# Graph layer two's last rows: squares and scaling moved to ScalarE on centred sums, one power moved on GpSimd

## The edit

First, POOL raises the variances of tiles 2 and 3 of the first feed-forward layer (`ln2b`) behind chunk 13 instead of chunk 15, and PE starts the first hidden layer of these tiles one step earlier in its weave (position 4 instead of 5). Second, POOL subtracts from tiles 0 to 2 of the rows `x2` their mean, and DVE adds the features to these centred rows. Since the features are normalised rows, whose mean is zero, the sums `x3` of tiles 0 to 2 have mean zero too: their variance is the mean of their squares, which ACT takes with `Square` and an accumulator, and their layer norm is a scaled copy, which ACT also makes. DVE keeps the statistics of tile 3 alone. POOL adds the means back to `x3` behind its last power. Third, ACT's Gelu table is loaded behind the two high parts of the turned rows instead of ahead of them.

```diff
@@ -91,6 +91,7 @@
 LG_BACK = [2, 4]
 TILE_BANK = [4, 0, 2, 0]
 LAST_BANK = 3
+CENTRED = 3
 KQ_BANK = [5, 4]
 PV2_BANK = [0, 0, 1, 6]
 ATTENDED = [0, 1, 3, 4, 2, 5, 6, 7, 8, 9]
@@ -169,6 +170,7 @@
         h_lo = sb("h_lo", [P, KT, 512], F32R)
         xbo = sb("xbo", [P, T, D])
         x1 = sb("x1", [P, T, D])
+        xc = x1
         x2 = sb("x2", [P, T, D])
         x3 = sb("x3", [P, T, D])
         xf = sb("xf", [P, T, D])
@@ -204,6 +206,7 @@
         w01 = sb("w01", [P, T, 2])
         oh = sb("oh", [P, T, E])
         ss = sb("ss", [P, T, 2])
+        x3_ss = sb("x3_ss", [P, CENTRED])
         rs = sb("rs", [P, T, 2])
         prec = sb("prec", [P, T])
         warm = sb("warm", [P, 1])
@@ -274,7 +277,7 @@
             h_lo_s y_mm acc_tr lg1_mm lg1_d lg1_tanh gate1 w_tr w_st wb_mm wb_made
             part_made acc_made fin_tr out_made power_in power_out split w1_made chain_v pool_chain
             zeroed zeroed_k zeroed_w wg_made wg1_made bd_hi bd_made ld_bd lg1_copied lg1_tr
-            fs_made lg0_copied lg0_tr warmed w_hi_a xbo_made centre_made wkq_mm wkq_made
+            fs_made centred x3_ss x3_whole lg0_copied lg0_tr warmed w_hi_a xbo_made centre_made wkq_mm wkq_made
             tops_read own_made""".split()
         S = {n: sem(n) for n in names}
         ld_adj = [sem(f"ld_adj{t}") for t in range(T)]
@@ -520,11 +523,11 @@
             then(nc.gpsimd.tensor_scalar(wg1_st[:, 0:E], l_("wg1"), 1.0, 0.0, ALU.mult, ALU.add))
             nc.gpsimd.tensor_tensor(wg1_st[:, E:2 * E], l_("wg1"), wg1_st[:, 0:E], ALU.subtract)\
                 .then_inc(S["wg1_made"], 1)
-            for c in range(WD_CHUNKS, 16):
+            for c in range(WD_CHUNKS, 14):
                 split(c)
             power("ln2b")
             pool.wait_ge(S["ln2"], 4)
-            for c in range(16, 21):
+            for c in range(14, 21):
                 split(c)
             power("f0")
             split(21)
@@ -533,6 +536,14 @@
             norms(0)
             split(23)
             norms(1)
+
+            def centred_rows(t):
+                pool.wait_ge(S["power_in"], POWER_NO[f"f{t}"] + 1)
+                nc.gpsimd.tensor_scalar(xc[:, t, :], x2[:, t, :], mv[:, t, 0:1], None, ALU.subtract)\
+                    .then_inc(S["centred"], 1)
+
+            for t in range(CENTRED):
+                centred_rows(t)
             norms(2)
             power("f2")
             power("f3")
@@ -540,6 +551,10 @@
             power("ln4a")
             power("ln4b")
             power("ln4c")
+            pool.wait_ge(S["ln4"], CENTRED)
+            for t in range(CENTRED):
+                nc.gpsimd.tensor_scalar(x3[:, t, :], x3[:, t, :], mv[:, t, 0:1], None, ALU.add)\
+                    .then_inc(S["x3_whole"], 1)
             for e in range(1, E - 2):
                 add_part(e)
 
@@ -765,11 +780,32 @@
             keys_normed(3)
             for i in ATTENDED[3:]:
                 attend(i)
+            def last_squares(t):
+                act.wait_ge(S["x3_made"], t + 1)
+                nc.scalar.activation(squares[:, t, :], x3[:, t, :], ACT.Square, scale=D ** -0.5,
+                                     accum_out=x3_ss[:, t:t + 1]).then_inc(S["x3_ss"], 1)
+
+            def last_rows_normed(t):
+                name = "ln4b" if t == 2 else "ln4a"
+                act.wait_ge(S["power_out"], POWER_NO[name] + 1)
+                at = POWER[name][0] + t % 2
+                nc.scalar.activation(xn[:, t, :], x3[:, t, :], ACT.Copy, scale=root[:, at:at + 1])\
+                    .then_inc(S["ln4"], 1)
+
+            def last_rows_high(i):
+                act.wait_ge(S["xT4_tr"], i + 1)
+                nc.scalar.copy(xT_hi[:, half_cols(i)], ps[:, 4 + i, 0:2 * P]).then_inc(S["xT4_hi"], 1)
+
+            last_squares(0)
+            last_squares(1)
+            last_squares(2)
+            last_rows_normed(0)
+            last_rows_normed(1)
+            last_rows_normed(2)
+            last_rows_high(0)
+            last_rows_high(1)
             act.wait_ge(S["warmed"], 3)
             nc.scalar.activation(warm[:, :], warm[:, :], ACT.Gelu).then_inc(S["warmed"], 1)
-            for i in range(2):
-                act.wait_ge(S["xT4_tr"], i + 1)
-                nc.scalar.copy(xT_hi[:, half_cols(i)], ps[:, 4 + i, 0:2 * P]).then_inc(S["xT4_hi"], 1)
 
             def logits1_copy():
                 act.wait_ge(S["lg1_mm"], 1)
@@ -1075,8 +1111,12 @@
             def kept(t):
 
                 dve.wait_ge(S["fr"], t + 1)
+                whole = x2
+                if t < CENTRED:
+                    dve.wait_ge(S["centred"], t + 1)
+                    whole = xc
                 nc.vector.scalar_tensor_tensor(out=xf[:, t, :], in0=f_sb[:, t, 0:D], scalar=0.5,
-                                               in1=x2[:, t, :], op0=ALU.mult, op1=ALU.add).then_inc(S["fs_made"], 1)
+                                               in1=whole[:, t, :], op0=ALU.mult, op1=ALU.add).then_inc(S["fs_made"], 1)
 
             def rows_statistics(t):
                 statistics(x2, [t])
@@ -1120,7 +1160,7 @@
             kept(2)
             kept(3)
 
-            def last_rows(i, tiles, bank, name):
+            def last_rows(i, tiles, bank):
 
                 w = len(tiles)
                 dve.wait_ge(S["pv2"], i + 1)
@@ -1131,22 +1171,28 @@
                     nc.vector.scalar_tensor_tensor(out=x3[:, t, :], in0=a[:, k, 0:D], scalar=rec[:, t:t + 1],
                                                    in1=xf[:, t, :], op0=ALU.mult, op1=ALU.add)\
                         .then_inc(S["x3_made"], 1)
-                for t in tiles:
-                    dve.wait_ge(S["x3_made"], t + 1)
-                    statistics(x3, [t])
-                variances(tiles, name)
-
-            last_rows(0, [0, 1], 0, "ln4a")
-            last_rows(1, [2], 1, "ln4b")
-            scaled(x3, xn, [0, 1], "ln4a", S["ln4"])
-            last_rows(2, [3], 6, "ln4c")
+
+            def last_variances(a, b, name):
+                dve.wait_ge(S["x3_ss"], b)
+                at = POWER[name][0]
+                nc.vector.tensor_scalar(base[:, at:at + b - a], x3_ss[:, a:b], LN_EPS, None, ALU.add)\
+                    .then_inc(S["power_in"], 1)
+
             def last_rows_low(i):
                 dve.wait_ge(S["xT4_hi"], i + 1)
                 nc.vector.tensor_tensor(xT_lo[:, half_cols(i)], ps[:, 4 + i, 0:2 * P], xT_hi[:, half_cols(i)],
                                         ALU.subtract).then_inc(S["xT4_lo"], 1)
 
+            last_rows(0, [0, 1], 0)
+            last_rows(1, [2], 1)
+            last_variances(0, 2, "ln4a")
+            last_rows(2, [3], 6)
+            last_variances(2, 3, "ln4b")
+            dve.wait_ge(S["x3_made"], T)
+            statistics(x3, [3])
+            variances([3], "ln4c")
             last_rows_low(0)
-            scaled(x3, xn, [2], "ln4b", S["ln4"])
+            dve.wait_ge(S["ln4"], CENTRED)
             scaled(x3, xn, [3], "ln4c", S["ln4"])
             last_rows_low(1)
 
@@ -1219,6 +1265,7 @@
                 return gate[:, t, last_e:E]
 
             dve.wait_ge(S["gate1"], 1)
+            dve.wait_ge(S["x3_whole"], CENTRED)
             for t in (2, 3):
                 last = rows_added(t, last_weight(t), r_("b2"))
             then(last)
@@ -1634,7 +1681,7 @@
                 weighted_values(1, 1, n)
             experts_by_part(0, 0, [(0, outputs_back, 1), (1, logits, 0), (1, attended_back, 1), (2, project_out, 1),
                                    (2, logits_back, 0)])
-            experts_tile(1, [(2, rows_back, 1), (5, first_hidden, 1)])
+            experts_tile(1, [(2, rows_back, 1), (4, first_hidden, 1)])
             experts_by_part(2, 1, [(1, features_back, 0), (2, keys_queries, 0), (2, logits, 1), (3, features_back, 1),
                                    (3, logits_back, 1)])
             experts_tile(3, [(0, keys_queries, 1), (2, keys_back, 0)])
```

## The computation

```python
def _layernorm(x, axis=-1, eps=1e-05):
    m = jnp.mean(x, axis=axis, keepdims=True)
    v = jnp.var(x, axis=axis, keepdims=True)
    return (x - m) / jnp.sqrt(v + eps)
...
    att = jax.nn.softmax(jnp.where(adj > 0, Kn @ Qn.T, NEG), axis=1)
    prop_fea = att @ features
    return (1.0 - KEEP_RATIO) * prop_fea + KEEP_RATIO * features     # KEEP_RATIO = 0.5
...
    x = x + _L0_gnn_ref(_layernorm(x, axis=-1), ...)
    x = x + _L0_ffn_ref(_layernorm(x, axis=-1)[None], ...)[0]
    x = x + _L1_gnn_ref(_layernorm(x, axis=-1), adj, L1_gnn_Wq, L1_gnn_Wk)
    x = x + _L1_ffn_ref(_layernorm(x, axis=-1)[None], ...)[0]
```

## Baseline

| what | value |
|---|---|
| time, median of 3 runs | 158.14 us (158.0 to 159.84) |
| the profiled execution's own time, and its span in the profile | 157.13 us, 155.3 us |
| PE busy, share of the span | 146.4 us, 94% |
| DVE, ACT and POOL busy | 117.4, 95.4 and 85.4 us |
| mean granted clock of TensorE | 0.999 |
| POOL's power of tiles 0 and 1 behind graph layer two | from 98.62 us, 0.70 us |
| ACT's high part of turned tiles 0 and 1 | from 100.66 us, 0.37 us |
| two transposes on PE that wait for nothing (L1395) | 0.38 us |

### One profiled run, no edit

How to read it: one execution, slowest core, us unless ns; L and a number is a source line. 1 busy time by engine, 2 the same in 40 slices (tenths; PEclk the granted TensorE clock), 3 DMA queues, 4 the chain that set the end, 5 groups by cost and what they waited for, 6 DMA issues and landing times.

```text
span 155.3 us, 2671 instructions
## 1 busy us (share of the span) xinstructions
PE 146.4 (94%) x854; PEld 109.3 (70%) x854; DVE 117.4 (76%) x339; ACT 95.4 (61%) x187; POOL 85.4 (55%) x120
## 2 busy tenths in 40 slices
PE   7898899899999999998999999879999999999991
PEld 2256576456686678786878988567888888888890
DVE  3779799666664289399959962946998999998973
ACT  3267668355789967069444367319894966876900
POOL 8879999979996999999547070310000033213030
PEclk9999999999999999999999999999999999999999
DMA  4997658998001984000000000000000000000002
GB/s 175 326 279 181 154 110 321 326 226 285 25 0 19 319 241 171 0 0 0 6 0 0 0 0 4 0 0 0 0 2 4 2 0 0 0 0 0 4 0 68
DMA packets 6925, 12.61 MB, mean 81 GB/s; under 512 B 1088, under 2 KB 1984, under 8 KB 6848
## 3 DMA queue, kind: packets, MB, share of 16 engines
q1 hardware_dynamic: 6224, 11.86, 25.4%
q0 software_dynamic: 288, 0.30, 0.9%
q10 hardware_dynamic: 400, 0.30, 0.7%
HBM read 10.22 MB, written 0.26 MB: 67 GB/s over the span
## 4 chain that ended last, share of the span: by engine, by line
PE 63%; POOL 11%; DVE 11%; ACT 5%; DMA 4%; issue 4%; POOLq 1%; DVEq 0%; ACTq 0%
PE ps L1258 59%; POOL w_lo L451 2%; DMA q_st<-h_lo 2%; POOL w_lo L450 2%; DMA x_sb<-in_x 2%; DVE xn L858 2%; POOL w_hi L447 2%; POOL root L439 2%; DVE stats L839 2%; POOL k_st L450 1%; ACT big L793 1%; PE ps L1324 1%; ACT part L612 1%; POOL k_st L451 1%; DVE w_hi L1164 1%
## 5 line engine op out<-in xcount | busy, mean ns | idle before, releaser
L473 POOL TENSOR_TENSOR o_sb<-o_sb,part 128x512 f32<-128x512 f32 x5 | 6.9, 1382 | 40.4 <-DVE part L1205 34.3
L890 DVE CUSTOM_DVE_ANT_0 ps<-ps,mask 128x512 f32<-128x512 f32 x32 | 22.0, 704 | 5.6 <-PE ps L1258 5.4
L793 ACT ACTIVATE big<-ps,early_sb 128x512 f32<-128x512 f32 x32 | 20.8, 684 | 8.4 <-PE ps L1258 8.3
L591 ACT ACTIVATE big<-ps 128x1024 f32<-128x1024 f32 x16 | 16.4, 1027 | 6.0 <-PE ps L1258 5.7
L1258 PE MATMUL ps<-q_st,k_st 128*128 128x256 f32 x64 | 18.3, 374 | 0.0
L1258 PE MATMUL ps<-k_st,q_st 96*128 96x512 f32 x32 | 13.9, 456 | 1.2 <-DVE mx L890 0.9
L1258 PE MATMUL ps<-maskT,identb 128*128 128x512 bf16 (+3 forms) x42 | 15.0, 357 | 0.0
L1258 PE MATMUL ps<-w_hi,h_hi 128*128 128x512 f32 (+1 forms) x36 | 14.1, 392 | 0.0
L1164 DVE TENSOR_TENSOR h_lo<-big,h_hi 128x512 fp32r<-128x512 f32 x16 | 12.6, 811 | 1.3 <-ACT h_hi L801 1.0
L1258 PE MATMUL ps<-w_lo,h_hi 128*128 128x512 f32 (+1 forms) x36 | 13.2, 368 | 0.0
L1258 PEld LDWEIGHTS ps<-q_st,k_st 128*128 128x128 f32 x64 | 12.5, 195 | 0.8
(11 more groups left out here) (261 smaller groups left out, 401.9 us busy)
## 6 DMA issues: line engine op xcount, KB each, us to landing
w_raw<-in_chunks SPq DMA_DIRECT2D x12, 256.0 KB, 6.9
adj_sb<-in_adj SPq DMA_DIRECT2D x4, 256.0 KB, 4.6
k_raw<-in_chunks SPq DMA_DIRECT2D x4, 256.0 KB, 3.5
big<-in_chunks SPq DMA_DIRECT2D x4, 256.0 KB, 3.4
late_sb<-in_late SPq DMA_DIRECT2D x1, 988.5 KB, 7.4
sel<-late_sb SPq DMA_DIRECT2D x1, 512.0 KB, 10.4
q_raw<-in_chunks SPq DMA_DIRECT2D x2, 256.0 KB, 4.8
early_sb<-in_early SPq DMA_DIRECT2D x1, 387.0 KB, 3.3
```

Source lines behind the costliest of these rows:

```text
L473: nc.gpsimd.tensor_tensor(acc[:, :], acc[:, :], part[:, e % 2, :], ALU.add).then_inc(S["acc_made"], 1)
L591: nc.scalar.activation(big[:, 2 * h:2 * h + 2, :], ps[:, b:b + 2, :], ACT.Exp, scale=DH ** -0.5)\
L793: nc.scalar.activation(whole[:, c, :], ps[:, (c + 1) % 4, :], ACT.Gelu, bias=e_("fb1", i, E * KT)).then_inc(S["h_act"], 1)
L890: nc.vector.tensor_tensor_reduce(out=ps[:, n % 2, :], in0=ps[:, n % 2, :], in1=mask[:, t, :], scale=1.0, scalar=-3e38, op0=ALU.add, op1=AL ...
```

## On the chip

The kernel now needs 1.0% less time.

The changed kernel takes 155.69 us (median of 4 runs, 155.41 to 156.5), against 158.07 us of the kernel before in the same comparison (4 runs, 157.13 to 159.84). The ratio is 0.9895, 95% interval 0.9858 to 0.9932: faster by about 1%. Runs in which the chip granted a lower clock are in the medians, but not in the ratios.

A forecast was written before the change was run, and what follows sets the result against it. PE was taken to bound the kernel, losing time only where the next operand is late. The sum was 158.14 - 0.8 - 0.65 + 0.1 = 156.8 us, with a range from 156.0 to 158.0 us.

The forecast's parts named there:

- POOL's late power: POOL's power for tiles 2 and 3 could start about 2 us earlier, saving about 0.2 us at PE's two transposes.
- The hidden layer one step earlier: PE's 0.58 us wait for ACT's hidden layer should go; with the transposes' wait, 0.8 us in all.
- The rows behind graph layer two: Two DVE waits of 0.33 us, before scaling tiles 0 and 1 and before the low part, should go: 0.65 us.
- the first power: Behind graph layer two, the first power was to start hardly earlier, since DVE now adds tile 2 ahead of it.
- The table load: Its 1.28 us fills ACT's idle 1.23 us ahead of the first Gelu, 0.1 to 0.3 us late; counted 0.1 us.
- The way to the other side: DVE sets graph layer two's end; table load and POOL's work delay the experts 0.9 us: 158.4 us, no chance given.
- the first gain: The 0.8 us expected from the earlier power and earlier hidden layer, ahead of the end of graph layer two.

## Review

### Why the prediction was right

I predicted 156.8 us, from 156.0 to 158.0 us, a gain of 1.35 us. The ratio of 0.9895 is a gain of 1.7 us (1.1 to 2.2 us) on 158.07 us, which gives 156.4 us; the median itself, 155.69 us, lies 0.3 us below my range. The main cause is the one forecast, in two parts that add up. PE lost time at two places, and both waits were shortened: in the traces the stretch from the attended rows to the end of the second graph layer fell from 37.90 to 36.97 us, and the rows behind that layer from 7.25 to 6.61 us. With the first part alone, the earlier power and hidden layer, the kernel had the same 36.97 us and took 156.44 us, against 157.60 us of the kernel before beside it. With the second part alone, the squares and copies on ACT behind the second graph layer, it had the 6.62 us; its time, 157.18 us against 157.60 us, is too uncertain to show 0.63 us by itself.

- **POOL's late power: right mechanism, too small a size.** I took 0.2 us, since the two transposes of PE behind it lasted 0.59 us against 0.38 us. With the power moved alone the stretch was 0.43 us shorter. I had counted only the stretched length of the transposes. They also began late: PE began its last matmul ahead of them at 65.63 us, such matmuls followed each other every 0.23 us, and the transposes began only at 66.10 us, 0.24 us late.
- **The hidden layer one step earlier: right mechanism, a little too small.** I took PE's idle 0.58 us ahead of the bias matmuls. With this step alone, the power still late, that wait vanished: the low part that the hidden layer needs ended at 67.75 us, and PE came for it at 68.39 us. From the transposes to the end of the wait it took 5.57 us instead of 6.26 us, 0.69 us less. The idle time reads less than the loss, because in the traces a matmul lasts 0.39 us while the next one follows 0.23 us after its start. The whole stretch was only 0.51 us shorter: POOL's power, started at 65.09 us instead of 64.98 us, held the transposes back, and they came 7.34 us behind those of the attended rows instead of 7.15 us.
- **What I had not counted there.** Both steps together took 1.13 us (0.44 and 0.69 us) from the time up to the end of the wait, and 0.20 us of it came back, where PE came early enough to wait for DVE: 0.06 us at the low parts of the hidden layer, the rest at the transposes of the next rows, whose weight load waited 0.36 us. One of DVE's four low parts took 0.95 us instead of 0.41 us, beside a split of POOL that took 0.94 us instead of 0.75 us, so the four took 2.17 us instead of 1.62 us. This is so in the kernels with the earlier power and not in the one with the earlier step alone: POOL waits for the power's input (0.28 us in the changed kernel), where it used to split, and its splits run later. The Trainium skill, "SBUF — State Buffer", section "Who interferes with whom", says that a DVE instruction with two SBUF inputs contends with a GpSimd instruction that reads SBUF. The low part and the split are of that kind, and the trace agrees with 0.54 us on the one low part. The stretch alone costs nothing: with the power moved alone the four took 2.14 us, and none of its gain came back. That all of the 0.20 us comes from it when PE comes earlier too is argued from the order of events, not shown alone.
- **The rows behind graph layer two: the sum right, in part by luck.** I took 0.65 us for two waits of 0.33 us each, DVE's scaling behind the power and DVE's low part behind ACT's high part; 0.64 us were measured. Both waits went, to 0.03 and 0.04 us. Two things that I put at nothing nearly cancel: the first power started 0.16 us earlier (1.61 us behind DVE's first reciprocal of these rows instead of 1.77 us), and from the start of the scaling to the high part it took 1.11 us instead of 1.01 us. The squares are enough by themselves: with them on ACT and the scaling back on DVE the rows took 6.41 us, 0.20 us less than in the changed kernel. They take the statistics of three tiles off DVE, which is then free when the power comes. Given that, the copies on ACT only lose time: two of them last 0.69 us there, and the two multiplications 0.48 us on DVE. With the copies on ACT and the statistics back on DVE the rows took 6.97 us. The wait behind the power went there too (0.03 us), but the copy of tile 2, ahead of the high part on ACT, waits for its own power, and the high part began 0.25 us behind the transposes instead of 0.03 us. The other order, with that copy behind the high part, was not run, so it is not shown how much the copies could bring without the squares.
- **The table load: the delay right, the price nothing.** I expected the first Gelu 0.1 to 0.3 us late and counted 0.1 us. From PE's first matmul of the second half to that Gelu it was 0.82 us instead of 0.63 us, so 0.19 us late, but from that matmul to the end both kernels took 51.2 us: PE had other matmuls to do. The load took 1.28 us in either place. The Trainium skill, "ScalarE: Activation LUTs", section "What ACT_TABLE_LOAD costs", gives about 1283 ns for the load, and the trace agrees. The same section adds a drain of about 1380 ns. Here the load began 0.02 us behind the high part ahead of it and the next activation 0.02 us behind the load, so no such drain is seen.
- **The way to the other side did not come.** I feared that DVE would swallow the first gain and that the table load and POOL's added work would delay the experts by 0.9 us, which would have given 158.4 us. DVE took 0.20 us of 1.13 us, and nothing was lost behind the third mark, PE's first matmul of the second half.

The medians differ by 2.4 us, more than the 1.57 us of the two stretches. Where the rest lies is not shown. Executions also differ ahead of both stretches: at the transposes of the attended rows the profiled executions of the two kernels and their variants, which run the same instructions up to there, differ by up to 1.06 us (58.79 to 59.85 us). In longer series, without the changed kernel beside it, the kernel before took 157.60 us (36 runs) and 157.37 us (10 runs), 1.9 and 1.7 us above the 155.69 us.

### What to carry to other kernels

A wait of the engine that bounds a kernel has two halves, the late start and the stretched length; read both before it is priced, the late start against the pace of the instructions ahead of it (here 0.23 us from one matmul to the next). When a tiny step (here a power of 0.70 us) stands behind bulk work on an engine that is nowhere near busy, move the step, and look at what the bulk work then runs beside. When work is moved to an idle engine to shorten a chain, try its pieces one by one: here, by the traces, the squares brought 0.84 us, and the copies that went with them took 0.20 us back.

### What the runs showed of the hardware

- Two float32 copies of 128x128 with a scale per row took 0.69 us on ACT and 0.48 us on DVE.
- `Square` and `Copy` ran on ACT between Exp and Gelu without a table load of their own: the only load in that stretch is the one ahead of Gelu.
- On POOL the power of a 128x2 tile took 0.68 to 0.70 us and that of a 128x1 tile 0.54 to 0.57 us: one column fewer saved about 0.14 us. Adding the mean back to three 128x128 tiles took 1.82 us, beside which DVE's low part of the turned rows, which reads one operand from PSUM, kept its 0.42 us.
- A DVE instruction of 128x2 elements, the input of the moved power, took 0.48 us in the kernel before, beside a split on POOL (62.20 to 62.93 us), and 0.17 us in the changed kernel, where POOL's split had ended (at 63.35 us).
